# Scores last among a step's TensorE work before the values, and the values' projection in eight pieces

### Which function is being tuned?

```python
xn = layernorm(x)                      # x: (2, 2048, 256)
Q, K, V = xn @ Wq + bq, xn @ Wk + bk, xn @ Wv + bv      # 16 heads of 64
scores = einsum('bhid,bhjd->bhij', Q, K)
columns = where(abs(j - i) <= 64, scores, 0.0)
out = softmax(columns) @ V
x = x + layernorm(out @ Wo + bo)
x = x + layernorm(ffn(layernorm(x)))   # silu(gate) * up, hidden 768
```

### Which lines change?

On TensorE, `scores` moves behind the projection of values, the transposes of x and the other pieces, directly ahead of the matmul with the values. Each step now has one piece of the values' projection of 256 columns; before, four steps of eight had one of 512. VectorE's `mask` moves behind the low parts of queries and keys and the copy of the values. ScalarE's order is not touched. Masks and small tiles are stored otherwise, which makes room for a tile of `diag`.

```diff
-ITEMS = [("qk", (2, 0)), ("qk",), ("qk",), ("qk", (2, 1)), ("qk",), ("qk",), ("qk", (3, 0)), ("qk", (3, 1))]
+QUARTERS = 4
+VQ = HD // QUARTERS
+ITEMS = [("qk", (2 + p // QUARTERS, p % QUARTERS)) for p in range(PAIRS)]
...
# TensorE, project_v
-                                                w["v", b][:, k, half * VH:(half + 1) * VH],
+                                                w["v", b][:, k, quarter * VQ:(quarter + 1) * VQ],
...
# TensorE, weights_times_values
-                pe.wait_ge(v_done, v_count(st.c, 0 if st.p < PAIRS // 2 else 1))
+                pe.wait_ge(v_done, v_count(st.c, st.p // 2))
...
# TensorE, step
                 if full:
                     projections(st, True)
-                    scores(st)
...
                     make_g()
+                if full:
+                    scores(st)
                 if reached(behind.k, 0) and (full or kk < LAG):
                     weights_times_values(behind)
...
# VectorE, values_out
-                nc.vector.tensor_copy(v[:, tile % 4, half * VH:(half + 1) * VH], bank_now[:, :]).then_inc(v_done, 1)
+                nc.vector.tensor_copy(v[:, tile % 4, quarter * VQ:(quarter + 1) * VQ], bank_now[:, 0:VQ]).then_inc(v_done, 1)
...
# VectorE, step
                 if full:
-                    if kk == 0:
-                        dve.wait_ge(edge_first, 16 * (i + 1))
-                    if kk == PAIRS:
-                        dve.wait_ge(edge_last, 16 * (i + 1))
-                    mask(st)
                     if st.p in X_AT:
                         x_lo(st.c + 1, 1 - st.cp, X_AT.index(st.p))
...
                         if reached(st.c, 1):
 
-                            dve.wait_ge(pv_mm, PAIRS * st.c - (PAIRS // 2 if what == (2, 0) else 0))
+                            dve.wait_ge(pv_mm, PAIRS * (st.c - 1) + 2 * what[1] + 2)
                         values_out(item_bank(m_), 2 * st.cp + what[0], what[1])
+                    if kk == 0:
+                        dve.wait_ge(edge_first, 16 * (i + 1))
+                    if kk == PAIRS:
+                        dve.wait_ge(edge_last, 16 * (i + 1))
+                    mask(st)
```

More of the change, by code:

```diff
@@ L51 @@
 XW = CHUNK + HALF
+MASK_AT = (0, WIN, P, 2 * WIN)
 BODY = 2 * PAIRS
@@ L98, in constants @@
     band = (np.abs(j - HALF - q) <= HALF).astype(np.float32)
-    turned = np.concatenate([band[:, P:], band[:, :P]], axis=1)
     edge = np.zeros((P, ITERS, 2, HALF), np.float32)
@@ L106, in constants @@
             edge[:, i, 1] = band[:, WIN - HALF:]
-    return {"band": np.stack([band, turned]), "edge": edge, "identity": np.eye(P, dtype=np.float32)}
+    return {"band": band, "edge": edge, "identity": np.eye(P, dtype=np.float32)}
 def build(nc, dram, out):
@@ L136, in build @@
                 "bias_col": sba("bias_col", [P, 3 * PAIRS]), "g": sba("g", [GROWS, BATCH, E]),
-                "masks": sba("masks", [P, 4, WIN]),
+                "masks": sba("masks", [P, 3 * WIN]),
                 "rt": sba("rt", [GROWS, CHUNK]), "r": sba("r", [P, 2, 2, GROWS]),
@@ L242, in _ @@
             sp.dma_start(keep["rt"][0:1, :], dram["bo"].rearrange("(a e) -> a e", a=1)).then_inc(bo_in, 16)
-            for at, kind in enumerate((0, 0, 1, 0)):
-                sp.dma_start(keep["masks"][:, at, :], dram["band"][kind]).then_inc(mask_in, 16)
+            for at in range(3):
+                sp.dma_start(keep["masks"][:, at * WIN:(at + 1) * WIN], dram["band"]).then_inc(mask_in, 16)
             sp.wait_ge(bo_in, 16)
-            sp.wait_ge(mask_in, 64)
+            sp.wait_ge(mask_in, 48)
         @block.scalar
@@ L436, in attention @@
         inv = sb("inv", [P, SLOTS, 4])
-        y_stats = sb("y_stats", [P, 2, 6])
-        y_meanvar = sb("y_meanvar", [P, 2, 2])
-        y_small = sb("y_small", [P, 5])
+        y_small = sb("y_small", [P, 21])
         y_var, y_rstd, spare = y_small[:, 0:2], y_small[:, 2:4], y_small[:, 4:5]
+        y_meanvar = y_small[:, 5:9].rearrange("p (t c) -> p t c", t=2)
+        y_stats = y_small[:, 9:21].rearrange("p (t c) -> p t c", t=2)
         def bank(name):
@@ L465, in attention @@
         DIAG = BATCH * PAIRS * GROWS
-        diag = v[:, 3, VH:VH + DIAG]
+        diag = sb("diag", [P, DIAG])[:, :]
         diag_part = {part: ot[part][:, PAIRS - 2:PAIRS, :].rearrange("p c t -> p (c t)")[:, 0:DIAG] for part in ("hi", "lo")}
@@ L562, in project_t, with project_v @@
                 return last
-            def project_v(dst, half, tile, xp):
+            def project_v(dst, quarter, tile, xp):
                 at = HALF if tile % 2 else HALF + P
@@ L638, in projections @@
                     else:
-                        tile, half = what
+                        tile, quarter = what
                         if tile == 3:
                             pe.wait_ge(xnt_lo, xnt_count(st.c + 1))
-                        last = project_v(item_bank(n)[:, :], half, tile, (st.cp + tile // 3) % 2)
+                        last = project_v(item_bank(n)[:, 0:VQ], quarter, tile, (st.cp + tile // 3) % 2)
                     last.then_inc(proj_mm, 1)
@@ L993, in x_lo, with values_out @@
                                         xnt["hi"][:, cp, half, :].bitcast(F32), ALU.subtract).then_inc(xnt_lo, 1)
-            def values_out(bank_now, tile, half):
-                nc.vector.tensor_copy(v[:, tile % 4, half * VH:(half + 1) * VH], bank_now[:, :]).then_inc(v_done, 1)
+            def values_out(bank_now, tile, quarter):
+                nc.vector.tensor_copy(v[:, tile % 4, quarter * VQ:(quarter + 1) * VQ], bank_now[:, 0:VQ]).then_inc(v_done, 1)
             def mask(st):
@@ L1008, in mask @@
                         out=s[:, slot, u, :], in0=ps_s[h][:, tile * WIN:(tile + 1) * WIN],
-                        in1=masks[:, 2 * st.cp + tile, :], scale=1.0, scalar=0.0, op0=ALU.mult, op1=ALU.max,
+                        in1=masks[:, MASK_AT[2 * st.cp + tile]:MASK_AT[2 * st.cp + tile] + WIN], scale=1.0, scalar=0.0, op0=ALU.mult, op1=ALU.max,
                         accum_out=m[:, slot, u:u + 1]).then_inc(masked, 1)
@@ L1231, in load @@
                 sp.dma_start(dst, src).then_inc(signal, 16)
-            first, last = masks[:, 0, 0:HALF], masks[:, 3, WIN - HALF:WIN]
+            first, last = masks[:, 0:HALF], masks[:, 3 * WIN - HALF:3 * WIN]
             load(0, 0, first, edge_first)
```

### Where does the old version spend its time?

The page is one execution under the profiler, slowest core; times in us unless marked ns, Lnnn a source line. Parts: engine busy times, 40 slices in busy tenths (PEclk is TensorE's granted clock), DMA queues, the critical chain, the costliest instruction groups (busy, mean ns, idle before and its releaser), DMA issues. The chain is left out here.

```text
span 1049.2 us, 25441 instructions
## 1 busy us (share of the span) xinstructions
PE 999.3 (95%) x8093; PEld 824.6 (79%) x8093; DVE 762.5 (73%) x2957; ACT 612.1 (58%) x1915; POOL 415.5 (40%) x785
## 2 busy tenths in 40 slices
PE   5899999999999999999999999999999998899996
PEld 3477878787888788878787878788878887789895
DVE  5776686868686868686868685858585868688885
ACT  4365565655565656565656565656565757465653
POOL 3442343524253434343434342525343433153535
PEclk9999999999999999999999999999999999899999
DMA  9000000000000000000000000000000002010101
GB/s 330 16 2 3 2 3 1 3 2 6 1 3 1 6 2 3 1 6 2 3 1 6 2 3 1 5 2 3 1 5 2 2 2 91 1 40 20 40 20 41
DMA packets 15494, 17.88 MB, mean 17 GB/s; under 512 B 2905, under 2 KB 14322, under 8 KB 15346
## 3 DMA queue, kind: packets, MB, share of 16 engines
q1 hardware_dynamic: 14642, 13.91, 4.0%
q10 hardware_dynamic: 704, 2.17, 0.5%
HBM read 11.88 MB, written 4.19 MB: 15 GB/s over the span
## 5 line engine op out<-in xcount | busy, mean ns | idle before, releaser
L1182 POOL TENSOR_SCALAR s<-s,neg_em,inv 128x256 f32<-128x256 f32 x512 | 276.7, 555 | 0.1
L850 ACT ACTIVATE s<-s,neg_m 128x256 f32<-128x256 f32 x512 | 252.3, 494 | 0.0
L1177 POOL TENSOR_TENSOR r<-em,inv 128x4 f32<-128x4 f32 x128 | 25.8, 201 | 474.9 <-DVE inv L1024 474.9
L1007 DVE CUSTOM_DVE_ANT_0 s<-ps_s,masks 128x256 f32<-128x256 f32 x512 | 186.6, 420 | 23.0 <-issue 23.0
L1074 DVE COPY pt<-ps_row 128x512 f32<-128x512 f32 x128 | 87.4, 683 | 113.0 <-PE ps_row L601 112.7
L656 PE MATMUL ps_row<-pt,v 128*64 128x128 f32 (+1 forms) x1536 | 139.4, 316 | 7.9 <-ACT pt L877 7.4
L656 PEld LDWEIGHTS ps_row<-pt,v 128*64 128x64 f32 x1536 | 91.4, 136 | 58.3 <-issue 26.8
L893 ACT ACTIVATE em<-neg_m 128x4 f32<-128x4 f32 x128 | 26.3, 206 | 155.3 <-DVE neg_m L1012 154.1
L1077 DVE TENSOR_TENSOR ot_lo<-ps_row,ot_hi 128x256 fp32r<-128x256 f32 x128 | 53.6, 419 | 62.9 <-ACT ot_hi L871 62.5
L850 ACT ACTIVATION_READ_ACCUMULATOR s<-s,neg_m 128x1 f32 x512 | 95.5, 187 | 0.0
L601 PE MATMUL ps_pt<-ident,s 128*128 128x128 f32 x512 | 83.9, 286 | 9.9 <-issue 9.7
(11 more groups left out here) (258 smaller groups left out, 2535.0 us busy)
## 6 DMA issues: line engine op xcount, KB each, us to landing
x_res<-in_x SPq DMA_DIRECT2D x8, 512.0 KB, 10.2
out<-f_y SPq DMA_DIRECT2D x16, 256.0 KB, 2.1
raw_k<-in_wk ACTq DMA_DIRECT2D x1, 1024.0 KB, 7.3
raw_v<-in_wv SPq DMA_DIRECT2D x1, 1024.0 KB, 10.0
raw_q<-in_wq ACTq DMA_DIRECT2D x1, 1024.0 KB, 11.2
raw_o<-in_wo SPq DMA_DIRECT2D x1, 1024.0 KB, 10.6
f_int_gate<-in_w_gate SPq DMA_DIRECT2D x1, 768.0 KB, 4.9
f_int_up<-in_w_up SPq DMA_DIRECT2D x1, 768.0 KB, 6.7
```

Of the source, the lines that this page charges most:

```text
L850: last = nc.scalar.activation(s[:, slot, u, :], s[:, slot, u, :], ACT.Exp, bias=neg_m[:, slot, u:u + 1], accum_out=total[:, slot, u:u + 1])
L1007: nc.vector.tensor_tensor_reduce(out=s[:, slot, u, :], in0=ps_s[h][:, tile * WIN:(tile + 1) * WIN], in1=masks[:, 2 * st.cp + tile, :], sca ...
L1182: last = nc.gpsimd.tensor_scalar(s[:, slot, u, :], s[:, slot, u, :], neg_em[:, slot, u:u + 1], inv[:, slot, u:u + 1], ALU.add, ALU.mult)
```

### What were the times without the change?

| what | before |
|---|---|
| device time, median of 3 runs | 1053.92 us (1053.41 to 1055.31) |
| span of the profiled execution | 1049.2 us |
| device time of this kernel, fastest run | 1053.41 us |
| busy over the whole span: PE, DVE, ACT, POOL | 999.3, 762.5, 612.1, 415.5 us |
| busy from 200 to 790 us: PE, DVE, ACT, POOL | 574.32, 427.61, 356.07, 236.70 of 590 us |
| TensorE idle before the matmul with the values (L656), whole span | 7.9 us, 7.4 of them until ACT's `pt` |
| output projection of one chunk, first start to the next transposes | 323.88 to 331.18 us |
| granted TensorE clock from 200 to 790 us | 1.00 |
| last pair of score matmuls to the start of a 128x128 group | 304.90 to 305.12 us |
| pairs of score matmuls among themselves | 304.79 to 304.90 us |

### Faster or slower?

Slower: a run takes 10.9% more time than it did.

The changed kernel took 1168.74 us (median of 4 runs, 1165.59 to 1169.47) against 1053.81 us for the kernel before on the same chip: a ratio of 1.109, 95% interval 1.107 to 1.111, 115 us slower. The profiled execution took 1169.47 us and its span is 1167.7 us.

A forecast was written before the change was run, and what follows sets the result against it. A ring between VectorE and ScalarE would make TensorE wait: 47.3 + 0.9 + 10.8 = 59.0 us a chunk against 52.1, 6.9 more, times 16 chunks 110 us, giving 1164, taken as 1160 us; range 1120 to 1195.

The forecast's parts named there:

- the ring: VectorE and ScalarE, from mask to next mask through pt, high parts, low parts and values copy: 6.76 us each ordinary step.
- The term that was too large: From the start of VectorE's mask to the end of ScalarE's exponentials: 4.07 us.
- seven ordinary steps: Steps of a chunk without the output projection, each 6.76 us: 47.3 us together.
- parts of x and r: Extra work in three of a chunk's steps: about 0.9 us a chunk.
- the step with the output projection: One step per chunk, where TensorE's 7.3 us, transposes and projections overlap most of the ring: about 10.8 us.
- The 52.1 us of before: A chunk of the kernel before, from 108 steps of 6.52 us in 704 us on TensorE.
- the sum of 59.0 us: A chunk of the changed kernel: 47.3, about 0.9 and about 10.8 us, 6.9 us more than before.
- opposite case: Engines run ahead of one another, TensorE stays the bound and saves 10 to 15 us: about 1042 us; chance of faster 0.05.
- the old ring of 5.18 us: Kernel before, mask, exponentials, ot_hi, ot_lo, normalisers, next mask: 5.18 us, which fits under TensorE's step.
- the 6.52 us: TensorE's step in the kernel before, from 432 first-half transposes, four a step, in 704 us.

### Why was the prediction right?

**What set the time.** The mask of the scores was moved on VectorE behind the low parts of queries and keys, and thus into one ring with ScalarE: mask, exponentials, `ot_hi` (the high part of the attention's output), `pt` (the copy of the transposed softmax weights), high parts, low parts, copy of the values, next mask, 6.51 us a step against 5.18 us from mask to mask before. TensorE stood idle for 101.2 us (7.9 before) ahead of the matmul with the values, nearly all of it until ScalarE's `pt`, and the kernel took 1168.74 us instead of 1053.81. This is shown and not only argued: with the mask alone moved late in the kernel before, it took 1160.37 us, and with just the copy of the values (0.34 us a step) taken out of the ring of the kernel after, 1134.65 us instead of 1168.74 us.

**The ring and its terms.** The prediction named that ring and its members in their order. It summed them to 6.76 us; measured were 6.51 us. The term that was too large is the first, from the mask's start to the end of the exponentials, and in it the part up to the start of `em`, the first of them: 1.99 us in the step that it was taken from, where VectorE's small multiplication took 0.42 us, against 1.70 us in the kernel after (302.43 to 304.13), where it took 0.17 us.

**The chunk.** The prediction set 47.3 us for seven ordinary steps, 0.9 us for parts of x and r and 10.8 us for the step with the output projection. Measured in a chunk away from the loop's edge: four steps at 6.50 to 6.52 us, three with x or r at 6.99, 6.84 and 6.76 us (1.1 us more than three ordinary ones), and 11.08 us with the output projection, 57.70 us in all, not 59.0. The 52.1 us of before, from which the difference was taken, was a mean over chunks with and without a loop's edge, and such a mean after, over twelve chunks, is 58.96 us. So the sum of 59.0 us came out right as a mean by luck, as two errors cancelled: the ordinary steps were set 1.7 us too long, and an edge of the loop (some 2 to 3 us in every second chunk) wasn't in the sum at all. The sum gave 1164 us and 1160 was forecast; 1168.74 us was measured.

**TensorE's gain.** The prediction's opposite case was that the engines run ahead of one another, the ring stays short and TensorE the bound; it would then gain about 0.1 us for each of one or two changes of shape in six steps of eight, for 1042 us in all. The engines did not run ahead: the ring's 6.51 us had no gap. The saving exists, some 0.2 us in a step: 5.06 us for a step of the kernel after that didn't wait, 5.27 us with the scores between projections and values' piece. The Trainium skill, TensorEngine Tiling (Array Packing), section Key Properties, says that a change of tiling mode drains the engine; the traces agree in so far as 0.21 us lie between the starts at a change of shape (from the last pair of scores to a 128-row group, 297.65 to 297.86 us with the eight pieces alone) against 0.12 us between pairs of scores. But the engine that gained was no longer the bound, so nothing of it reached the end. There was little to win in the plain steps in any case. The prediction said that the old ring of 5.18 us fits under TensorE's step, but the 6.52 us that it set beside it is a mean that holds the output projection; plain steps before already came 5.18 us apart, the ring's own time, and 5.20 us apart in the kernel with scores last and neither long ring (1078.07 us).

**What the prediction missed.** It put the loss on the mask's place alone. Scores last on TensorE, together with two items (a projection of queries and keys and a piece of the values) in each step, close a second ring even with the mask early: the mask comes late in time, the low parts stand behind it, and the next projection of queries and keys needs the bank that they empty, since with two items in each step that projection gets the same one of two PSUM banks (buffers that matmuls write to) every time. With the mask put back early and scores left last, the kernel took 1160.73 us, and TensorE waited 89.4 us for `key_lo`, 5.88 us a plain step. With the banks in turns and the copy of the values early besides, it took 1078.07 us; which of these two opens the second ring was not tested apart. So the costs do not add up: the mask late alone costs 106 us, scores last with the eight pieces 106, everything together 115, and undoing only the move that the prediction blamed gives back 8 us. The eight pieces and the other storing of masks by themselves cost 10 us (1064.18 us). Scores last with the four pieces of before were not run.

### What carries over to other kernels?

Before an engine's program is reordered for that engine's sake, follow each result once around through the others until the same instruction comes again, one turn later, and add up the starts along the way: the longest such ring against the bound engine's step decides, and it needs no engine to be full. Move one instruction across another only after asking whether the other one waits for something that comes after this one's result. And expect a second ring right behind the first, through buffers that now come free later: the number of items per step decides whether two banks really alternate.

### What did the runs show of the hardware?

**A pause at the loop's edge, and the clock behind it.** At each of six passes from one body of the hardware loop to the next TensorE's first group, the transposes, stood waiting for nothing that the profile shows: 9.7 us in six times before, 17.4 us after, 18.0 us with the banks in turns. The Trainium skill, Runtime: NRT & Kernel Launch, section Instruction fetch mechanics, says that a taken branch to a target outside the current window forces a fetch before execution goes on; the place of the pauses agrees with that, and no run here tests it. One pause of the kernel after and what followed it, on TensorE:

```profile
281.49 1.11 PE L604 MATMUL ps_pt<-ident,s 128*128 128x128 f32 x4 [3.00 <-issue]
282.39 1.06 PE L604 MATMUL ps_row<-ident,s 128*128 128x128 f32 x4
283.10 0.78 PE L563 MATMUL ps_proj<-xnt_hi,wq_hi 128*128 128x256 f32 x2
```

And the stages of that stretch (stage, us; busy us and count of PE, PEld, DVE, ACT, POOL; granted clock, DMA share, GB/s):

```profile
278.00:281.00 3.00, 0.49 (x10) 0.25 (x5) 2.92 (x14) 0.14 (x3) 2.04 (x4) 0.68 0.03 5
281.40:285.00 3.60, 3.51 (x17) 3.52 (x18) 1.01 (x3) 2.51 (x10) 0.00 (x0) 0.50 0.10 23
285.00:289.00 4.00, 4.00 (x36) 3.35 (x37) 2.20 (x10) 1.17 (x3) 3.48 (x6) 0.88 0.01 4
```

After the 3.00 us pause the granted clock was 0.50, the level of 1.2 GHz. From the transposes to the end of the projection of keys took 4.32 us (281.49 to 285.81) instead of 2.34 us (315.46 to 317.80). In the kernel before, the six pauses were 1.46 to 1.88 us long and the clock behind each of them was 1.00. In the kernel with the banks in turns the pause at 364.46 us was 3.01 us, followed by a granted clock of 0.55. The length of the pause alone doesn't decide it: in the kernel with the mask put back early the clock was 0.54 behind a pause of 2.08 us (629.90 to 633.50 us) and 1.00 behind one of 2.15 us (397.90 to 401.50 us).

What this costs shows in the kernel with the banks in turns, whose chunks away from the edge are as short as before (50.9 against 51.01 us). Twelve chunks with six edges took 640.05 us in it (211.27 to 851.32 us, by the starts of `em`) and 621.54 us in the kernel before (203.05 to 824.59 us). Of these 18.5 us, 8.3 are the longer pauses (18.0 less 9.7), and the other 10 or so, an estimate by difference, lie in the slower steps behind them. Another 8.2 us were lost before the first of these chunks began; what they are was not looked into. Why the pause is longer in one kernel than in another was not tested.
